# A graph-attention block: the second layer's weight loaded behind the row load of the eighth head, and its preparation steps spread over other heads

## The edit

The load of the second layer's weight moves in SyncE's program from behind the row load of head 4 (counted from 0; so ahead of that of head 5) to behind that of head 7. The steps on the other engines move to other heads: the maximum of `W_out` across partitions from head 2 to 1, its scales from 2 to 3, its high part from 3 to 4, its low part from 4 to 5, the second weight's sum from 6 to 8, its total from 7 to 9, its squares from 8 to 10, their total from 9 to 11, and the quantisation from 11 to 13. No operation is added or taken away.

```diff
                 sp.wait_ge(masks_ready, (h - 1) * UG)
                 row_load(h)
-                if h == 4:
+                if h == 7:
                     sp.wait_ge(wo_ready, 1)
                     sp.dma_start(wstage3, w_l1.rearrange("(c p) n -> p c n", p=P)).then_inc(w1_in, 16)
...
-                if h == 2:
+                if h == 1:
                     pool.wait_ge(wo_part_ready, 1)
                     pool.partition_all_reduce(pc("wo_max"), pc("wo_part"), P, RMAX).then_inc(wo_max_ready, 1)
-                if h == 7:
+                if h == 9:
                     pool.wait_ge(w1_sum_ready, 1)
...
-                if h == 9:
+                if h == 11:
                     pool.wait_ge(w1_ss_ready, 1)
...
-                if h == 3:
+                if h == 4:
                     wout_high()
-                if h == 6:
+                if h == 8:
                     weight_sum()
-                if h == 8:
+                if h == 10:
                     weight_squares()
...
-                if h == 2:
+                if h == 3:
                     wout_scales()
-                if h == 4:
+                if h == 5:
                     wout_low()
-                if h == 11:
+                if h == 13:
                     quantise_weights()
```

## What the kernel has to compute

```python
# layer 0: graph attention
h = maximum(layernorm(x), 0)
seq = (h @ W_seq).reshape(N, H, DH)
scores = leaky_relu(score1[:, :, None] + score2[:, None, :], 0.2) + (1 - adj) * -65500
hidden = einsum('hij,jhd->ihd', softmax(scores), seq).reshape(N, D)
x = x + elu(hidden @ W_out + b_out)
# layer 1: a quantised graph convolution
h = maximum(layernorm(x), 0)
w_norm = (weight - mean(weight)) / std(weight, ddof=1)      # weight: 512 x 512
weight_q = weight_quant(w_norm, wgt_alpha, 3)
support = relu(act_quant(h) @ weight_q)                      # scales left out here
x = x + adj @ act_quant(support)                             # scales left out here
```

## The kernel as it stood

| | before |
|---|---|
| time, median of 3 runs | 688.04 us (687.07 to 690.37) |
| the profiled execution, its own time | 691.78 us |
| its span in the profile | 690.0 us |
| busy: TensorE matmul | 576.5 us (84%) |
| busy: VectorE | 555.4 us (80%) |
| busy: ScalarE | 499.1 us (72%) |
| busy: GpSimd | 163.0 us (24%) |
| the chain that ended last: VectorE, TensorE, ScalarE, DMA | 45%, 27%, 10%, 3% |
| ScalarE's idle time ended by a row load (`s1row<-s_rows`) | 27.3 us |
| VectorE's idle time ended by a row load | 12.0 us |

### Profiler output for the unedited kernel

The page is one execution under the profiler, slowest core; times in us unless marked ns, Lnnn a source line. Parts: engine busy times, 40 slices in busy tenths (PEclk is TensorE's granted clock), DMA queues, the critical chain, the costliest instruction groups (busy, mean ns, idle before and its releaser), DMA issues.

```text
span 690.0 us, 21676 instructions
## 1 busy us (share of the span) xinstructions
PE 576.5 (84%) x9669; PEld 482.2 (70%) x9669; DVE 555.4 (80%) x674; ACT 499.1 (72%) x384; POOL 163.0 (24%) x195
## 2 busy tenths in 40 slices
PE   0179995495989894799989999979999979899998
PEld 0145662495989894799989999979999835444443
DVE  2699995589999945999998999999999359997222
ACT  3378983999999509999999898699881067886100
POOL 2355650501111200111112502202201145552000
PEclk9999998697999998799999999999999989999999
DMA  6357872111010040101110110110104200000222
GB/s 229 137 184 247 299 267 77 51 64 62 3 64 3 4 175 12 63 9 58 64 65 3 64 64 3 64 65 3 64 3 160 89 1 2 1 0 2 91 77 76
DMA packets 14528, 51.18 MB, mean 74 GB/s; under 512 B 2272, under 2 KB 2528, under 8 KB 10336
## 3 DMA queue, kind: packets, MB, share of 16 engines
q1 hardware_dynamic: 14432, 49.72, 20.1%
HBM read 45.39 MB, written 4.33 MB: 72 GB/s over the span
## 4 chain that ended last, share of the span: by engine, by line
DVE 45%; PE 27%; issue 12%; ACT 10%; DMA 3%; POOL 2%; SPq 0%; DVEq 0%; POOLq 0%; ACTq 0%
DVE region L735 12%; DVE region L743 11%; PE bank L949 8%; PE bank L966 8%; ACT region L512 7%; DVE sums L752 5%; PE bank L953 4%; PE bank L921 3%; DMA s1row<-s_rows 2%; DVE sums L765 2%; DVE vtmp L779 2%; DVE vparts L856 1%; DVE region L824 1%; DVE lnst L826 1%; DVE region L836 1%
## 5 line engine op out<-in xcount | busy, mean ns | idle before, releaser
L949 PE MATMUL bank<-vparts,region 128*128 128x132 f16 x4096 | 374.4, 223 | 60.7 <-POOL vparts L400 23.8
L949 PEld LDWEIGHTS bank<-vparts,region 128*128 128x128 fp8e4 x4096 | 370.1, 98 | 63.0 <-issue 63.0
L953 PE MATMUL bank<-vparts,adjT 128*128 128x66 f16 x4096 | 373.8, 194 | 0.0
L953 PEld LDWEIGHTS bank<-vparts,adjT 128*128 128x128 fp8e4 x4096 | 367.8, 99 | 0.2 <-issue 0.2
L512 ACT ACTIVATE region<-s1row,sharps 128x2048 fp8e4<-128x2048 f32 x176 | 335.0, 1987 | 27.3 <-DMA s1row<-s_rows 27.3
L743 DVE TENSOR_TENSOR region<-region,adjT 128x2048 uint32<-128x2048 uint32 x64 | 146.5, 2289 | 18.9 <-ACT region L512 18.0
L735 DVE TENSOR_SCALAR region<-s1row,negs 128x2048 uint8<-128x2048 f32 x80 | 125.8, 1588 | 12.0 <-DMA s1row<-s_rows 12.0
L400 POOL TENSOR_TENSOR vparts<-vtmp,vparts 128x1056 f16<-128x1056 f32 x16 | 54.7, 3417 | 297.9 <-ACT vparts L482 291.0
L752 DVE TENSOR_REDUCE sums<-bank 128x132 f32<-128x264 f32 x128 | 49.0, 419 | 17.1 <-PE bank L953 17.1
L966 PE MATMUL bank<-region,adjT 128*128 128x512 f16 x256 | 56.1, 379 | 0.0
L1017 PE MATMUL bank<-wout,region 128*128 128x512 f16 x192 | 47.3, 399 | 0.0
(11 more groups left out here) (129 smaller groups left out, 566.8 us busy)
## 6 DMA issues: line engine op xcount, KB each, us to landing
region<-in_adj SPq DMA_DIRECT2D x16, 1024.0 KB, 5.4
s1row<-s_rows SPq DMA_DIRECT2D x16, 1024.0 KB, 4.7
region<-in_x SPq DMA_DIRECT2D x16, 256.0 KB, 3.1
region<-in_x SPq DMA_DIRECT2D x4, 1024.0 KB, 9.2
out_x<-s1row SPq DMA_DIRECT2D x16, 256.0 KB, 2.0
region<-in_L_gnn_W_seq SPq DMA_DIRECT2D x1, 1024.0 KB, 6.4
vparts<-in_L_gnn_W_out SPq DMA_DIRECT2D x1, 1024.0 KB, 7.7
vparts<-in_L_gnn_weight SPq DMA_DIRECT2D x1, 1024.0 KB, 6.8
```

What stands on the lines that cost most here:

```text
L949: pe.matmul(bank[b][:, q * HC:(q + 1) * HC], masks[:, j % SLOTS, key, tile], vparts[:, j % 2, key, :], start=key == 0 and q == 0, stop=Fal ...
L953: ins = pe.matmul(bank[b][:, q * HC + 2 * C:(q + 1) * HC], adjT8[:, key, tile], vparts[:, j % 2, key, 2 * C:HC], start=False, stop=key == ...
```

## On the chip

New time over old: 0.9861, so faster.

| | before | after |
|---|---|---|
| time, median | 689.03 us (4 runs, 687.07 to 690.37) | 678.58 us (4 runs, 677.82 to 682.12) |
| ratio to before, 95% interval | | 0.9861 [0.9816, 0.9905] |
| the profiled execution, its own time | 691.78 us | 677.82 us |
| its span | 690.0 us | 676.0 us |

What follows compares the result with a forecast made beforehand. VectorE was taken to set the head stage's pace where no load is late. 688.04 us less 15.85 us for head 5's late row gave 672.2 us; with part of a possible extra gain, 671.5 us, range 668 to 675.5 us.

Steps and rivals of the forecast that it cites:

- The late row of head 5 costs 15.85 us: Head stage, end of head 4's combine to head 6's first mask: 42.04 us should become 26.19 us, taking away 15.85 us.
- Behind head 7's row load the wait costs nothing: SyncE's queue: wout_low runs at the end of head 5, head 8's row isn't due until head 6 is masked; no cost.
- Head 5 becomes a normal head and wout_low, 26.19 us: VectorE, head 4's combine to head 6's first mask: normal head 23.83 us plus wout_low 2.36 us, 26.19 us in all.
- The other moves shift equal work between heads with a head of slack: Other moved steps in the head stage: equal work changes heads with a head of slack or more; no time counted.
- The wait of 2.55 us in head 9 may be a remnant of the late head's backlog: VectorE's 2.55 us wait for TensorE in head 9 may come from the late head's backlog; a small extra gain is possible.
- The rival that was named: TensorE limits behind head 5, a moved step like quantisation stalls a head: some 692 us; chance of over 0.5% slower 0.02.

## Afterwards

### Why the prediction was right in its direction and wrong in its size

The main cause of the gain is the row load of head 5, which no longer stands behind the second weight's load and its wait. The main cause of its being 10 us and not 16 is that TensorE loses up to 4.8 us at each edge of its loop over heads (where the loop goes round, ahead of heads 4, 8 and 12), and that two of the VectorE steps, where they stood before, cover two of these edges: with the load moved alone the head stage became 15.16 us shorter, with the whole change 10.11 us.

- **"The late row of head 5 costs 15.85 us": right.** Before, VectorE waited 9.37 us for the row and the stretch of head 5 took 42.04 us in place of 26.19 us. After, ScalarE's idle time for rows is 1.6 us in place of 27.3 us. When the changed kernel was given the late row back, for head 6, by moving the weight's load alone, it took 693.51 us in place of 678.58 us: 14.9 us for the row, with a wait of 9.41 us.
- **"Behind head 7's row load the wait costs nothing": right.** VectorE has no wait for a row in the profile after but the 2.79 us ahead of head 0.
- **"Head 5 becomes a normal head and wout_low, 26.19 us": wrong, the first of the two steps that failed.** It took 28.98 us. The step took VectorE as the only limit of a head without late rows. TensorE has little to spare: at the full clock it does 229 matmuls in 10 us, so the 512 of a head take 22.4 us against VectorE's 23.85 us. Ahead of heads 4, 8 and 12, where its loop goes round, it is idle for 3.0 to 3.4 us, and around each of these gaps the granted clock fell to the lower level (0.53 over 3.6 us behind the first). VectorE meets that lag a head later, as a wait of 2.40 us in head 5. Before, the late row hid it, as TensorE had the time to catch up: it stood idle for 14.4 us ahead of head 5. With the loop written for eight heads to an iteration, which leaves only the edge ahead of head 8, the kernel took 672.3 us and the stretch of head 5 no longer had the wait.
- **"The other moves shift equal work between heads with a head of slack": wrong, and the larger of the two.** The sum put these moves at nothing; in the head stage they cost 5.05 us (1.76 us of it is the wait in head 5, which is so much shorter where wout_low stays in place, and some 0.5 us falls to the clock, which fell at the edge ahead of head 8 in the one profile and not in the other). The work is equal, the place is not. The quantisation takes VectorE 3.8 us. At the end of head 11 it stood just ahead of the edge before head 12 and gave TensorE that time; at the end of head 13 it comes after VectorE has already waited 2.61 us in head 13. The two stretches that hold it and the edge, from head 11 to 12 and from 13 to 14, went from 27.63 + 23.85 = 51.48 us to 23.89 + 30.70 = 54.59 us. wout_low, 2.34 us, went the same way, from the end of head 4, ahead of VectorE's wait in head 5, to the end of head 5, behind it. With the load moved alone and all steps left in place, the head stage was 5.05 us shorter than with the whole change, the wait in head 5 was 0.64 us and that in head 13 was gone; the kernel took 675.18 us, 3.4 us less than with the whole change, though the intervals of the two times overlap.
- **"The wait of 2.55 us in head 9 may be a remnant of the late head's backlog": wrong.** It is 2.48 us after, with no late head ahead of it. It is the edge before head 8: with that edge alone left in the loop it is still there, 2.00 us.
- **The sum.** In the head stage: 15.85 us for the row, less 2.80 us for the wait in head 5 (28.98 - 23.84 - 2.34), less 3.11 us for the quantisation's new place, is 9.9 us. The head stage became 10.11 us shorter and the median 10.45 us. The rival that was named, TensorE as the limit behind head 5 and a stall from the late quantisation, was the right mechanism at about a third of the size that was given to it.

What TensorE waits for at an edge is not shown by a run that changes it. The traces have a coincidence: at all 16 edges of the six profiles a 16 KB transfer on the queue `q8 instruction` starts 0.1 to 0.7 us after TensorE stops (at 234.27, 335.40 and 433.65 us in the profile after), and TensorE goes on 1.8 to 2.0 us after the end of that transfer.

The Trainium skill (Runtime: NRT & Kernel Launch, "Instruction fetch mechanics") says that a taken branch to a target outside the pages that the engine holds forces a fetch before it can go on. The traces agree, by these transfers and in that the gap stands at the loop's edge and goes with it (3.35 us, one in place of three, with eight heads to an iteration); that the fetch is all that fills the gap was not shown.

### What to carry to other kernels

In a queue that runs in order, look at what stands behind each wait: a load that nobody needs for many heads held up one that was due at once, and one line of the diff brought 15 us of the head stage. Before work is moved off a spot, see which lag of another engine it covers there: equal work moved from ahead of VectorE's waits for a late TensorE to behind them cost some 5 us of the head stage. When an engine seems to have time to spare (TensorE 22.4 us of work in a head of 23.85 us), check its worst stretch, here the loop's edge, and not the mean.

### What the runs showed of the hardware

- An edge of TensorE's loop over heads cost 3.0 to 3.4 us of idle time in the profile after (2.9 to 3.6 us in all six), and with the fall of the clock 4.8 us at the first one. The profile put the gap down to VectorE's reductions, which had been over for 6 us; what told the edge was its place, every four heads, and the run with fewer edges.
- The clock fell at 12 of the 16 edges of the six profiles, anywhere from 0.5 us before to 1.4 us after TensorE went back to work: in the profile after 1.3 us after it at head 4, 0.5 us before it at head 8, 0.2 us after it at head 12. At four edges, behind gaps of 3.0 to 3.4 us, it stayed at the upper level (1.00), so the same gap has two prices.
- The stage ahead of the heads, which no edit touches, differs by up to 4.2 us between the six profiles (its end at 112.97 to 117.17 us), so differences of a few us are better read inside a stage than from two spans.
